# A routed SwiGLU block with an int8 linear behind it: 16 sorted tiles in 19 masked pairs, first product made transposed

### Which function is being tuned?

```python
def _L0_xattn_ref(hidden_states, token_ids, Wg, Wu, Wd):      # all three are ctx
    expert_ids = jnp.minimum(tid // tokens_per_expert, E - 1)
    for e in range(E):
        g = jax.nn.silu(jnp.einsum('bsd,fd->bsf', hidden_states, Wg[e]))
        u = jnp.einsum('bsd,fd->bsf', hidden_states, Wu[e])
        y = jnp.einsum('bsf,df->bsd', g * u, Wd[e])
        out = jnp.where((expert_ids == e)[..., None], y, out)
...
def _L0_ffn_ref(x, weight, bias):
    w_scale = w_max / QMAX                                     # by row of the weight
    w_q = jnp.clip(jnp.round(weight / w_scale), QMIN, QMAX).astype(jnp.int8)
    x_scale = jnp.maximum(x_max / QMAX, 1e-12)                 # by token
    x_q = jnp.clip(jnp.round(x / x_scale), QMIN, QMAX).astype(jnp.int8)
    acc = jnp.einsum('bnd,od->bno', x_q.astype(jnp.int32), w_q.astype(jnp.int32))
    y = acc.astype(jnp.float32) * x_scale.astype(jnp.float32) * w_scale[None, None, :]
    return y + bias
...
x = x + jnp.tanh(g_xattn[0]) * _L0_xattn_ref(_layernorm(x, axis=-1), ids, ctx, ctx, ctx)
x = x + jnp.tanh(g_ffn[0]) * _L0_ffn_ref(_layernorm(x, axis=-1), L0_ffn_weight, L0_ffn_bias)
```

### What was edited?

The tokens are sorted by expert without padding: 16 full tiles. A tile may hold tokens of several experts, so the pipeline runs over 19 pairs (tile, expert) along the sorted list. Each pair computes its whole tile with its expert's matrix; the residual multiplies y by a coefficient that is 0 on lanes of other experts and adds it to the tile in place. Normalization, int8 part and output run once for each of the 16 tiles. The first product has the expert's weights as the loaded operand and the normalized tokens as the streamed one, so h comes out with features on partitions, and ps_aT is no more. Both statistics move from ScalarE's sums to bn_stats and bn_aggr on VectorE; xn and the rounding t move from VectorE to GpSimd. Each expert has its own scale. The transposing of experts 2 and 3 stands within the first two steps. The rounding of the ffn weight moves to GpSimd. The Fori loop is written out.

```diff
-    NT = N // P + E - 1
+    T = N // P
+    J = T + E - 1
...
-            def product(bank_out, hi, lo, w0, chunks=range(K)):
-                for c in chunks:
-                    w_hi, w_lo = (wt[:, bass.ds(w0 + (part * K + c) * D, D)] for part in range(2))
-                    lhs_hi, lhs_lo = hi[:, c * P:(c + 1) * P], lo[:, c * P:(c + 1) * P]
-                    pe.matmul(bank_out[:, :], lhs_hi, w_hi, start=(c == 0), stop=False)
-                    pe.matmul(bank_out[:, :], lhs_lo, w_hi, start=False, stop=False)
-                    mm = pe.matmul(bank_out[:, :], lhs_hi, w_lo, start=False, stop=(c == K - 1))
...
-                    turn(bank["aT"], two["a"][b]).then_inc(R["aT_ready"], 1)
+            def first_product(j):
+                b = j % 2
+                if j == 0:
+                    e0, x0 = 0, 0
+                else:
+                    e0 = pe.value_load(pair_ei[0:1, j:j + 1], min_val=0, max_val=E - 1) * WCOLS
+                    x0 = pe.value_load(pair_ti[0:1, j:j + 1], min_val=0, max_val=T - 1) * D
+                pe.wait_ge(unit_lo, 2 * min(j, E - 1) + 2)
+                pe.wait_ge(R["xlo"], min(j, T - 1) + 1)
+                after(pe, R["alo"], j - 1)
+                for f in range(K):
+                    to = ps_h[:, b * D + f * P:b * D + (f + 1) * P]
+                    for k in range(K):
+                        hi, lo = (w_at(e0, part, k, f * P, P) for part in range(2))
+                        x_hi = xhi[:, :, :].rearrange("p t d -> p (t d)")[:, bass.ds(x0 + k * P, P)]
+                        x_lo = xlo[:, :, :].rearrange("p t d -> p (t d)")[:, bass.ds(x0 + k * P, P)]
+                        pe.matmul(to, hi, x_hi, start=(k == 0), stop=False)
+                        pe.matmul(to, hi, x_lo, start=False, stop=False)
+                        mm = pe.matmul(to, lo, x_hi, start=False, stop=(k == K - 1))
+                mm.then_inc(R["h"], 1)
+                return e0
...
+            for s in range(STEPS):                       # TensorE, STEPS = J + 4
+                if 0 <= s - 7 < T:
+                    int8_product(s - 7)
+                if 0 <= s - 6 < T:
+                    turn_rounded(s - 6)
+                if s + 1 < T:
+                    turn_x(s + 1)
+                if s < J:
+                    e0[s] = first_product(s)
+                if s < 2:
+                    unit(4 + 2 * s)
+                    unit(5 + 2 * s)
+                if s == 6:
+                    ffn_weight_turned()
+                if 0 <= s - 1 < J:
+                    second_product(s - 1, e0[s - 1])
...
+            def first_residual(j):                       # VectorE
+                dve.wait_ge(R["y"], j + 1)
...
+                    t = dve.value_load(pair_ti[0:1, j:j + 1], min_val=0, max_val=T - 1)
+                    row = xg[:, bass.ds(t, 1), :].rearrange("p a d -> p (a d)")
+                after(dve, R["x1"], j)
+                dve.scalar_tensor_tensor(out=row, in0=ps_y, scalar=y_coef[:, j:j + 1], in1=row,
+                                         op0=ALU.mult, op1=ALU.add).then_inc(R["x1"], 1)
...
+            for s in range(STEPS):                       # VectorE
+                if 0 <= s - 2 < J:
+                    first_residual(s - 2)
+                if 0 <= s - 5 < T:
+                    x1_stats(s - 5)
+                if s + 2 < T:
+                    x_stats(s + 2)
+                if s == 0:
+                    norm(3)
+                    pair_scales()
+                if s + 1 < T:
+                    x_low(s + 1)
+                if 0 <= s - 5 < T:
+                    x1_amax(s - 5)
+                if s < J:
+                    gated(s)
+                if 0 <= s - 7 < T:
+                    second_scaled(s - 7)
+                if s < 2:
+                    unit_low(4 + 2 * s)
+                    unit_low(5 + 2 * s)
+                if s == 4:
+                    ffn_steps()
+                if s < J:
+                    a_low(s)
...
+            for s in range(STEPS):                       # GpSimd
+                if s + 2 < T:
+                    x_rstd(s + 2)
+                    x_norm(s + 2)
+                if s + 7 < T:
+                    gather(s + 7)
+                if 0 <= s - 5 < T:
+                    x1_rstd(s - 5)
+                    biased(s - 5)
+                if 0 <= s - 8 < T:
+                    scatter(s - 8)
+                if 0 <= s - 5 < T:
+                    rounded(s - 5)
+                if s == 5:
+                    ffn_scaled()
+                if 0 <= s - 7 < T:
+                    summed(s - 7)
```

More of the change, by code:

```diff
@@ new lines, in routed_swiglu_and_int8_ffn @@
+        slot_f = sb("slot_f", [P, C], f32)
+        slot = sb("slot", [P, C], i32)
+        lane = sb("lane", [P, C], i32)
+        tile_of = sb("tile_of", [P, C], i32)
+        before = sb("before", [P, P], bf16)
+        not_before = sb("not_before", [P, P], bf16)
+        minus_ones = sb("minus_ones", [P, P], bf16)
+        iota_lane = sb("iota_lane", [P, P], f16)
+        iota_tile = sb("iota_tile", [P, T], f32)
+        token_no = sb("token_no", [P, C], f32)
+        lane_hot = sb("lane_hot", [P, C, P], f16)
@@ L113, in routed_swiglu_and_int8_ffn @@
[L113 to L124, removed]
+        xg = sb("xg", [P, T, D], f32)
@@ new lines, in routed_swiglu_and_int8_ffn @@
+        rtot = sb("rtot", [P, T], f32)
+        xs = sb("xs", [P, T], f32)
+        xn = [sb(f"xn{b}", [P, D], f32) for b in range(2)]
+        sil = [sb(f"sil{b}", [P, D], f32) for b in range(2)]
+        ahi = [sb(f"ahi{b}", [P, D], f16) for b in range(2)]
+        alo = [sb(f"alo{b}", [P, D], f16) for b in range(2)]
+        xc = [sb(f"xc{b}", [P, D], f32) for b in range(2)]
+        t_ = [sb(f"t{b}", [P, D], f32) for b in range(2)]
+        q_ = [sb(f"q{b}", [P, D], bf16) for b in range(2)]
@@ L146, in routed_swiglu_and_int8_ffn @@
[L146 to L152, removed]
+        ffn_diaged, ffn_rounded, ffn_turned = sem("ffn_diaged"), sem("ffn_rounded"), sem("ffn_turned")
@@ L154, in after @@
+        ffn_ready, step_ready, bias_ready = sem("ffn_ready"), sem("step_ready"), sem("bias_ready")
+        names = ("bn1 mv1 ve1 rs1 xn xT xhi xlo h silu a ahi alo y x1 bn2 mv2 ve2 rs2 xc amax m127 rtot "
+                 "t tT q acc xs yt x1b o")
+        R = {n: sem(f"{n}_done") for n in names.split()}
         def after(eng, s, n):
-            if not (isinstance(n, int) and n <= 0):
+            if n > 0:
                 eng.wait_ge(s, n)
-        EARLY = len(gathered_first)
-        LOOP0, LOOP1, LAST = 6, 14, NT + 5
@@ L161, in routed_swiglu_and_int8_ffn @@
[L161 to L210, removed]
@@ L212, in exists, with w_at @@
-        def exists(t):
-            return not isinstance(t, int) or 0 <= t < NT
+        STEPS = J + 4
+        def w_at(e0, part, j, f, n):
+            return wt[:, bass.ds(e0 + (part * K + j) * D + f, n)]
         block = es.enter_context(nc.Block())
@@ L219, in _, with rows @@
         def _(sp):
[L220 to L228, removed]
+            def rows(e):
+                return ctx[e, :, :].rearrange("(c p) j -> p c j", p=P)
+            sp.dma_start(ctx_sb[:, 0, 0:K // 2, :], rows(0)[:, 0:K // 2, :]).then_inc(ctx_in[0], 16)
+            sp.dma_start(ctx_sb[:, 0, K // 2:K, :], rows(0)[:, K // 2:K, :]).then_inc(ctx_in[E], 16)
+            for e in range(1, E):
+                sp.dma_start(ctx_sb[:, e, :, :], rows(e)).then_inc(ctx_in[e], 16)
+            sp.dma_start(gates[:, 0:1], g_xattn.rearrange("(a n) -> a n", a=1).to_broadcast([P, 1]))\
+              .then_inc(gates_in, 16)
+            sp.dma_start(gates[:, 1:2], g_ffn.rearrange("(a n) -> a n", a=1).to_broadcast([P, 1]))\
+              .then_inc(gates_in, 16)
+            sp.wait_ge(gathered[2], 16)
             sp.dma_start(ffn_sb[:, :, :], ffn_weight.rearrange("(c p) j -> p c j", p=P)).then_inc(ffn_in, 16)
@@ L332, in _, with biased @@
-            steps(gp, stages)
-            gp.wait_ge(scattered[0], 16 * ((NT + 1) // 2))
-            gp.wait_ge(scattered[1], 16 * (NT // 2))
+            x_rstd(0)
+            x_norm(0)
+            gather(3)
+            x_rstd(1)
+            x_norm(1)
+            for t in range(4, 7):
+                gather(t)
+            def biased(i):
+                if i == 0:
+                    gp.wait_ge(bias_ready, 1)
+                gp.wait_ge(R["x1"], i + E)
+                after(gp, R["o"], i - 2)
+                gp.tensor_tensor(x1b[i % 3][:, :], xg[:, i, :], bias_row[:, :], ALU.add).then_inc(R["x1b"], 1)
@@ new lines, in a_high, with x1_centre @@
+            def a_high(j):
+                b = j % 2
+                act.wait_ge(R["a"], j + 1)
+                after(act, R["y"], j - 1)
+                act.activation(ahi[b][:, :], ps_h[:, b * D:(b + 1) * D], ACT.Copy).then_inc(R["ahi"], 1)
+            def x1_centre(i):
+                act.wait_ge(R["mv2"], i + 1)
+                after(act, R["t"], i - 1)
```

(189 more changed lines are left out.)

863 lines of the change are left out of this document (370 added, 493 removed).

### Where does the old version spend its time?

One profiled execution on the slowest core, in us unless ns is written; L12 is line 12 of the kernel. 1 busy time (PEld: TensorE's weight loads), 2 busy tenths in 40 slices (PEclk: granted clock), 3 DMA queues, 4 the chain that ended last, 5 costly groups with the idle time before them and its releaser, 6 DMA issues.

```text
span 196.3 us, 3424 instructions
## 1 busy us (share of the span) xinstructions
PE 155.2 (79%) x854; PEld 84.8 (43%) x864; DVE 152.6 (78%) x387; ACT 119.0 (61%) x241; POOL 108.6 (55%) x144
## 2 busy tenths in 40 slices
PE   0080397799989999999999999999999999995400
PEld 0080394344455554545545545535445455442200
DVE  2923799787999797798897897977988987887930
ACT  2479998556486856766666667577666646437200
POOL 4007677851323366656665674665566556665780
PEclk9996579999999999999999999999999999999995
DMA  3896698752000010110001101101101011100030
GB/s 44 324 390 205 148 324 298 209 165 39 3 0 0 3 45 3 50 40 17 1 0 57 53 0 53 53 0 55 53 1 55 3 53 53 53 3 37 17 118 0
DMA packets 6285, 14.86 MB, mean 76 GB/s; under 512 B 1343, under 2 KB 1343, under 8 KB 6272
## 3 DMA queue, kind: packets, MB, share of 16 engines
q0 software_dynamic: 3040, 9.18, 14.1%
q1 hardware_dynamic: 2944, 5.51, 8.5%
q10 hardware_dynamic: 288, 0.00, 0.1%
HBM read 10.49 MB, written 4.98 MB: 79 GB/s over the span
## 4 chain that ended last, share of the span: by engine, by line
PE 35%; DVE 33%; issue 12%; ACT 9%; DMA 6%; POOL 2%; DVEq 1%; SPq 0%; POOLq 0%; ACTq 0%
DVE xn L720 9%; PE ps_acc L555 7%; DVE x L687 6%; PE ps_xT L486 5%; ACT ahi L435 5%; PE ps_aT L486 4%; DMA ctx_sb<-in_ctx_dram 4%; DVE wt L763 4%; PE ps_y L513 3%; PE ps_y L512 3%; PE ps_y L511 3%; DVE small L855 2%; PE ps_h L511 2%; DMA xg<-in_x_dram,gather_row 2%; DVE small L848 2%
## 5 line engine op out<-in xcount | busy, mean ns | idle before, releaser
L511 PE MATMUL ps_h<-wt,xhi 128*128 x76 | 28.8, 379 | 1.4 <-DVE wt L763 1.1
L411 ACT ACTIVATE xc<-x,small 128x512 f32<-128x512 f32 x19 | 13.7, 722 | 26.0 <-DVE small L691 26.0
L512 PE MATMUL ps_h<-wt,xlo 128*128 x76 | 28.8, 379 | 0.0
L513 PE MATMUL ps_h<-wt,xhi 128*128 x76 | 28.8, 379 | 0.0
L280 POOL TENSOR_TENSOR small<-small,half 128x1 f32<-128x1 f32 x19 | 10.7, 563 | 32.1 <-DVE small L702 32.1
L261 POOL DMA_INDIRECT xg<-in_x_dram,gather_row x19 | 18.7, 985 | 17.1 <-DVE no_token L677 12.2
L511 PE MATMUL ps_y<-wt,ahi 128*128 x72 | 27.3, 379 | 0.0
L512 PE MATMUL ps_y<-wt,alo 128*128 x72 | 27.3, 379 | 0.0
L513 PE MATMUL ps_y<-wt,ahi 128*128 x72 | 27.3, 379 | 0.0
L268 POOL TENSOR_TENSOR small<-small,half 128x1 f32<-128x1 f32 x19 | 10.7, 564 | 26.0 <-DVE small L713 26.0
L289 POOL TENSOR_TENSOR x1b<-x,bias_row 128x512 f32<-128x512 f32 x19 | 24.1, 1267 | 1.3 <-DVE o L870 1.0
(11 more groups left out here) (150 smaller groups left out, 332.8 us busy)
## 6 DMA issues: line engine op xcount, KB each, us to landing
ctx_sb<-in_ctx_dram SPq DMA_DIRECT2D x3, 1024.0 KB, 10.3
ctx_sb<-in_ctx_dram SPq DMA_DIRECT2D x2, 512.0 KB, 12.8
ffn_sb<-in_L_ffn_weight_dram SPq DMA_DIRECT2D x1, 1024.0 KB, 6.2
xg<-in_x_dram,gather_row POOLq DMA_INDIRECT x19, 3.9
bias_in<-in_L_ffn_bias_dram SPq DMA_DIRECT2D x1, 256.0 KB, 7.7
out_dram<-o,row_now POOLq DMA_INDIRECT x16, 2.8
out_dram<-yt,scatter_row POOLq DMA_INDIRECT x2, 2.2
gates<-in_g_xattn_dram ACTq DMA_DIRECT2D x1, 0.5 KB, 2.7
```

The source lines that it names most:

```text
L511: pe.matmul(bank_out[:, :], lhs_hi, w_hi, start=(c == 0), stop=False)
L512: pe.matmul(bank_out[:, :], lhs_lo, w_hi, start=False, stop=False)
L513: mm = pe.matmul(bank_out[:, :], lhs_hi, w_lo, start=False, stop=(c == K - 1))
```

### How long did it take before?

| what | before |
|---|---|
| time, median of 3 runs | 198.67 us (198.24 to 198.89) |
| span of the profiled execution | 196.3 us |
| time of the profiled execution itself | only its span is given |
| TensorE busy (x matmuls) | 155.2 us, 79% (854) |
| VectorE busy (x instructions) | 152.6 us, 78% (387) |
| ScalarE busy | 119.0 us, 61% (241) |
| GpSimd busy | 108.6 us, 55% (144) |
| DMA moved | 14.86 MB |

### Did it help?

Run time went up by 19.3%.

| | before | after |
|---|---|---|
| time, median | 198.78 us (198.24 to 198.93) | 237.22 us (236.38 to 237.37) |
| ratio | | 1.193, 95% interval 1.191 to 1.196 |
| span of the profiled execution | 196.3 us | 234.6 us |
| profiled steady step (one tile, one pair) | 7.69 us | 9.3 us |
| TensorE busy (x matmuls) | 155.2 us (854) | 186.1 us (1444) |

What follows compares the result with a forecast made beforehand. TensorE was to pace full steps at some 7.4 us, GpSimd near 7.7; start 25, steps 2x8, 3x6.2, 10x7.7, burst 3, 4x6.4 and drain 18 gave 183 us of span, 185 as time; forecast 184 us, range 174 to 195.

Steps and rivals of the forecast that it cites:

- The failed step: First product on TensorE: 48 matmuls cost 2.75 us where 12 cost 2.6, with weight loads staying hidden.
- The price of 48 short matmuls: First product on TensorE: 0.057 us for each 128-column matmul, taken from four bf16 transposes that each had their own load.
- TensorE as the pace of the step, 7.4 to 7.7 us: Full steady steps: some 7.4 us by TensorE; ten steps entered the sum at 7.7 us.
- The last four steps at 6.4 us: Last pairs, with no tile left to prepare: four steps of 6.4 us each.
- GpSimd, 7.25 us of work, 3 us for the rounding burst: GpSimd per step: 7.25 us of work, 7.7 with gaps; ffn weight rounding adds 6 us, perhaps 3 reaching TensorE.
- VectorE, about 7.3 us a step: VectorE per step: loses xn and t, takes both statistics, and lands at about 7.3 us.
- Two first steps of 8 us: First two steps, with the last two experts' weights in them: 8 us each.
- The start at 25 us: Kernel start: first product can begin after one expert and one tile, at 25 us against 32.4 before.
- The drain, 18 us behind a last step of 6.4: Kernel end: 18 us for last gate, second product, int8 part and scatter, after the last 6.4 us step.
- The rival: GpSimd and VectorE together bound sixteen of nineteen pairs at 8.7 us a step: 202 us; slower overall given 0.06.

### Why was the prediction wrong?

The prediction was 184 us (174 to 195); 237.2 us were measured, 19% above the kernel before, where a gain of 7% was forecast. The failed step: "48 cost 2.75 us where 12 cost 2.6: loads stay hidden". The loads did stay hidden, but the sum had no term for the register operations that make the 48 matmuls' addresses, and the first product took 4.84 us. This is the main cause: with every address of the first product fixed, and nothing else changed, the time fell from 237.2 to 211.1 us, 26.1 of the 38.4 us by which the change made the kernel slower. (A step below is the time of one of the 19 pairs of tile and expert, counted from 0; t is GpSimd's rounded tile, which TensorE turns.)

- **The price of 48 short matmuls.** 0.057 us each, taken from the bf16 transposes, is right for the array: with every address of the first product fixed, the same 48 loads and 48 matmuls took 2.84 us. It was wrong for this kernel. Expert and tile come from registers, and their addresses take register operations in TensorE's own instruction stream. The trace records 36 of them for 48 matmuls that last 0.056 us each, where the kernel before had 8 for 12 matmuls of 0.215 us. They add 2.0 us to each first product, 0.056 us for each operation. With the weights' addresses alone fixed 8 operations were left, the first product took 3.14 us and the kernel 214.7 us. In that kernel matmuls with the tokens' address in a register started 0.055 us apart wherever no register operation stood between them, so it is the operation that costs and not the use of the register.
- **Load and matmul together.** The Trainium skill, page "TensorE: Matmul & The Clock Gate", section "Back-to-back issue gap", states some 81 ns per matmul for a lasting stream of loads and matmuls with 128 columns and 56 ns for the matmul alone. Here the runs differ from it, and they decide: 56 ns from start to start with each load in it, once the addresses are fixed (48 in 2.84 us, to the last one's end). The Trainium skill, page "Advanced Engine Details and Errata", section "Sequencer Loop", says that control instructions are executed in the sequencer's own code while engine instructions are pushed to a queue. The traces agree: the third pair, behind a second product at half clock, got its matmuls at 0.056 us each from what was queued, and the steady pairs got theirs at 0.101 us.
- **TensorE as the pace of the step, 7.4 to 7.7 us.** Right in kind, wrong in size: 9.3 us, 1.6 us of it more than the kernel before. One sign in the trace told it without a run: in steps 15 to 17 TensorE has no tile left to turn, 0.44 us of work less, yet these steps took 9.1 to 9.3 us, where most before them took 9.2 to 9.4. In place of the turn stood 0.38 to 0.43 us of idle time in front of the first product, in which the two register loads of the pair ran. With work taken away and the step unchanged, the array wasn't the bound.
- **The last four steps at 6.4 us.** Only the turn of a tile (0.44 us) leaves TensorE there; the int8 product and the turn of t still run. By the prediction's own 7.4 us that makes 7.0. With all addresses fixed, and t made ahead of bias and scatter, steps 15 to 17 took 7.0 to 7.1 us, in the changed kernel 9.1 to 9.3.
- **GpSimd, 7.25 us of work, 3 us for the rounding burst.** xn and t were priced at 1.27 us, from a sum of two tensors; a pass with one tensor and two scalars took 0.77 and 0.70 us. So the listed work was overestimated by 1.1 us a step, and the gather of a tile, 1.05 us in each of the first nine steps, was left out. What the prediction didn't see is GpSimd's order: bias and scatter stood ahead of t, on which TensorE waits. In the changed kernel the slow first product mostly hid this. With fixed addresses it came out as steps of up to 9.2 us with shorter ones down to 7.1 between them; putting t first as well gave 203.1 us, 8.1 us less, with steps of 7.1 to 7.7 us. With the product in the tokens-loaded form of the kernel before, and all else as in the change, the time was still 224.8 us; its trace shows the same waits for t (1.0 us), but t was not put first there, so that this is the whole reason is not shown. The burst of the ffn weight, two steps earlier, gave some 1 us, where 3 were allowed.
- **VectorE, about 7.3 us a step.** It was busy for 34.2 of the 50 us from 100 to 150 us, 6.4 us a step, and was not the bound.
- **Two first steps of 8 us.** They took 25.6. The units that turn the weights of experts 2 and 3 share one PSUM tile, which shows as two waits of 2.68 us; the second product behind them ran at a granted clock of 0.53, after TensorE had been busy for 9.2 us of 15; and the second pair had the slow first product. Without these units the time was 227.5 us, 9.7 us less.
- **The start at 25 us.** The first product started at 29.0 us, most of its 48 matmuls at a granted clock of 0.5 (0.107 us apart). What held it until 29.0 was not tested.
- **The drain, 18 us behind a last step of 6.4.** From the last first product to the end it was 33.1 us in the changed kernel, 8.7 us more than these 24.4, and 28.5 us in the kernel before. No run took this part apart.
- **The rival.** The strongest way to the other side was put at 202 us, by VectorE and GpSimd together, with VectorE's register load ahead of the residual. It took the right side and the wrong engine. In the changed kernel that load showed as 0.5 us ahead of the residual on an engine 58% busy.

What adds up: slow first product 26.1 us, GpSimd's order 8.1 us behind it, and 4.3 us more to the kernel before. The order of these shares is that of the runs: putting t first with the register operations left in was not run, so its share alone isn't known. The units in the first steps (9.7 us when left out alone) are larger than the 4.3 us left over. That suggests that three tiles less to prepare and no turn of the gated product did gain something, and were outweighed. These parts were not all taken away in one run, so that is not shown.

### What carries over to other kernels?

Count TensorE's instruction stream as an engine of its own: a matmul of 128 columns lasts 0.056 us, and 36 register operations for 48 of them added 2.0 us to 2.84 us, while 8 for 12 matmuls of 512 columns (0.215 us each) showed nothing. Before making a product transposed with dynamic operands, count register operations per matmul, and read the pace from starts in the timeline, as the busy time hides the gaps. Where one in-order engine serves another, put what the pacing engine waits for (here t) ahead of what only ends the tile (bias, scatter).

### What did the runs show of the hardware?

- A load of 128x128 float16 weights hides wholly behind a matmul of 128 columns: 0.056 us from start to start with a new load for each, for 48 in a row, and 0.107 us at the lower of the two clock levels (1.2 GHz).
- Register operations that make operand addresses set the pace of short matmuls: groups of three matmuls took 0.40 us with three operations, 0.25 us with two and 0.17 us with none. Matmuls with a register address and no operation between them started 0.055 us apart.
- The records of TensorE can show 96% busy (48.2 of 50 us from 100 to 150 us) with the array idle for some 40% of the first product (2.84 us of work in 4.84), as each record of a short matmul spans 0.23 us.
- Two loads of a value into TensorE's registers took 1.4 us of its instruction stream. They cost the array nothing while enough was queued, 0.15 to 0.5 us with less queued, and 0.74 to 0.97 us in some pairs where it had just waited for a semaphore.
- GpSimd made 128x512 float32 out of one tensor and two scalars per lane in 0.70 to 0.77 us, and out of two tensors in 1.26 us.
